# A new order of steps and of PSUM pairs in a latent attention with two local-attention layers behind it

### What is the reference?

```python
x = x + attn(layernorm(x))     # x (2, 1024, 128), 16 heads, rope 64 + nope 32, value 32
# in attn, causal where marked:
a1 = _attn(q, k1, v1, causal=True)      # keys from a 32-wide latent
a2 = _attn(q, ks, vs, causal=False)     # the 32 best tokens by x @ w_imp
a3 = _attn(q, kw, vw, causal=True)      # keys projected from x
out = (g[:, 0] * a1 + g[:, 1] * a2 + g[:, 2] * a3) @ w_proj
x = x + ffn(layernorm(x))      # ffn: two layers, each
#   token shift, qkv, l2norm, rotary, attention of 8 heads in windows of 64,
#   projection, token shift, layernorm, gelu-gated MLP
```

### What does the change do?

Both strings are replaced. Every step stays, in its number and its work; no function changes. In ORDER, the 64 `W` steps stood in 56 runs on TensorE (49 of them single), and now stand in 41 (25 single), counted over the steps in which TensorE takes part. The `W` steps lag a little further behind their `S` steps. The first key and query steps, `ynT`, `gate`, and the 14 `fl` steps stand in another order at the beginning, `b2` steps, `qp`, `kp` and `wp` have moved by a few places, and many steps fill another pair. The order of `later.0` to `later.3` and the steps around them differs at the end; SyncE, which alone executes them, has them after `mt.7` in both. In LAYERS, the steps of the first layer's tiles (0, 1, 2) are interleaved in another way, and so the banks fall differently.

```diff
 ORDER = """
-kA.0:1 qA.0:2 qt.0 ynT.0:0 kB.0:1 qp.0 ql.0 qh.0 qBl.0 kt.0 qB.0:0 wvo.0:2 kl.0 kh.0 kC.0:0 kCl.0 imp.0:2 top.0.0 fl.0 fl.1 mx.0.0.0.2:0 fl.2
-mx.0.1.0.2:1 kp.0 fl.3 fl.4 mx.0.0.0.1:0 mx.0.0.0.0:2 fl.5 mx.0.1.0.0:1 mx.0.1.0.1:0 mx.0.0.1.2:2 fl.6 kp.1 qp.1 mx.0.0.1.1:0 mx.0.1.1.0:1 fl.7
-mx.0.0.1.0:2 mx.0.1.1.2:0 fl.8 mx.0.1.1.1:1 fl.9 gate.0:0 fl.10 mt.0:0 top.0.1 kB.1:1 fl.11 kA.1:0 S.0.0.0:2 fl.12 fl.13 kt.1 S.0.0.1:2 mx.1.1.0.1:1
...
+kA.0:0 qh.0 qA.0:2 qt.0 fl.0 qp.0 kB.0:1 kp.0 qBl.0 ql.0 kCl.0 qB.0:0 kC.0:2 ynT.0:0 kh.0 kt.0 fl.1 fl.2 fl.3 kp.1 kl.0 imp.0:2 gate.0:2 top.0.0 fl.4
+fl.5 wvo.0:2 mx.0.0.0.1:1 mx.0.0.0.2:0 mx.0.1.0.2:1 mx.0.1.0.0:2 mx.0.0.0.0:1 mx.0.1.0.1:0 mx.0.0.1.1:1 mx.0.0.1.2:2 mx.0.0.1.0:1 mx.0.1.1.2:0 fl.6
+mx.0.1.1.0:2 mx.0.1.1.1:1 fl.7 qp.1 mt.0:2 top.0.1 kA.1:0 kB.1:2 fl.8 fl.9 fl.10 kt.1 S.0.0.0:0 fl.11 fl.12 mx.1.0.1.1:2 mx.1.0.1.2:1 fl.13 S.0.0.1:0
...
-mx.3.0.1.0:2 S.2.7.0:1 mx.3.0.0.1:0 W.2.5 S.2.7.1:2 wp.1 mt.3:2 kl.2 qp.4 qB.2:0 qBl.2 b2s.1:1 W.2.6 den.2:2 W.2.7 kC.2:1 S.3.0.0:2 fin.2 S.3.0.1:0
...
-den.6:2 W.6.7 S.7.2.1:2 S.7.3.0:1 W.7.0 S.7.3.1:0 S.7.4.0:2 fin.6 W.7.1 later.2 W.7.2 S.7.4.1:0 S.7.5.0:1 S.7.5.1:0 later.3 S.7.6.0:1 b2s.3:2 b2p.2
-W.7.3 S.7.6.1:1 b2m.3:2 W.7.4 W.7.5 S.7.7.0:1 b2n.3 S.7.7.1:1 b2t.3:0 wp.5 W.7.6 den.7:0 wp.6 W.7.7 fin.7 b2p.3 wp.7
...
+S.6.6.0:0 S.6.6.1:1 S.6.7.0:2 W.6.5 S.6.7.1:1 fin.6 S.7.0.0:2 S.7.0.1:0 S.7.1.0:1 S.7.1.1:2 W.6.6 den.6:0 W.6.7 S.7.2.0:1 S.7.2.1:2 W.7.0 S.7.3.0:1
+S.7.3.1:0 S.7.4.0:2 S.7.4.1:0 W.7.1 W.7.2 W.7.3 W.7.4 later.0 S.7.5.0:2 S.7.5.1:0 S.7.6.0:2 b2s.3:0 b2m.3:0 S.7.6.1:1 W.7.5 S.7.7.0:1 S.7.7.1:2
+b2t.3:1 wp.5 W.7.6 den.7:1 b2p.3 W.7.7 later.1 wp.6 wp.7 later.2 b2n.3 later.3 fin.7
 """
...
 LAYERS = """
-rq.0.0 T.0.0 T.0.1 aq.0.0 rk.0.1 ak.0.1 av.0.1 ak.0.0 T.0.2 ao.0.1 av.0.0 nk.0.1 av.0.2 nk.0.0 rk.0.0 aq.0.1 ak.0.2 nq.0.0 aq.0.2 tq.0.0
-tk.0.0 rq.0.1 tk.0.1 tq.0.1 kn.0.0 ao.0.0 kn.0.1 rq.0.2 nq.0.1 rk.0.2 nk.0.2 s0.0.0 kn.0.2 tq.0.2 s1.0.0 s0.0.1 w0.0.0 e0.0.0 tk.0.2 e1.0.0
...
+T.0.0 T.0.1 aq.0.0 nq.0.0 rq.0.0 ak.0.1 ak.0.0 T.0.2 nk.0.1 aq.0.2 rk.0.1 rk.0.0 av.0.0 tq.0.0 nk.0.0 rq.0.2 ak.0.2 av.0.2 ao.0.2 aq.0.1 kn.0.0 tk.0.0
+kn.0.1 nk.0.2 av.0.1 rq.0.1 rk.0.2 tq.0.2 s0.0.0 tk.0.1 tq.0.1 e0.0.0 nq.0.1 s1.0.0 e1.0.0 kn.0.2 ao.0.1 s1.0.1 w0.0.0 s0.0.1 tk.0.2 w1.0.0 p0.0.0
...
 """
```

More of the change, by code:

```diff
@@ L381 @@
 ORDER = """
-kA.0:1 qA.0:2 qt.0 ynT.0:0 kB.0:1 qp.0 ql.0 qh.0 qBl.0 kt.0 qB.0:0 wvo.0:2 kl.0 kh.0 kC.0:0 kCl.0 imp.0:2 top.0.0 fl.0 fl.1 mx.0.0.0.2:0 fl.2
-mx.0.1.0.2:1 kp.0 fl.3 fl.4 mx.0.0.0.1:0 mx.0.0.0.0:2 fl.5 mx.0.1.0.0:1 mx.0.1.0.1:0 mx.0.0.1.2:2 fl.6 kp.1 qp.1 mx.0.0.1.1:0 mx.0.1.1.0:1 fl.7
-mx.0.0.1.0:2 mx.0.1.1.2:0 fl.8 mx.0.1.1.1:1 fl.9 gate.0:0 fl.10 mt.0:0 top.0.1 kB.1:1 fl.11 kA.1:0 S.0.0.0:2 fl.12 fl.13 kt.1 S.0.0.1:2 mx.1.1.0.1:1
-top.0.2 S.0.1.0:2 S.0.1.1:0 mx.1.0.1.2:2 top.0.3 S.0.2.0:1 S.0.2.1:0 W.0.0 W.0.1 mx.1.1.1.0:1 S.0.3.0:0 kept.0.0 W.0.2 mx.1.0.0.0:2 S.0.3.1:0
@@ L386 @@
[L386 to L393, removed]
@@ L394 @@
-mx.3.0.1.0:2 S.2.7.0:1 mx.3.0.0.1:0 W.2.5 S.2.7.1:2 wp.1 mt.3:2 kl.2 qp.4 qB.2:0 qBl.2 b2s.1:1 W.2.6 den.2:2 W.2.7 kC.2:1 S.3.0.0:2 fin.2 S.3.0.1:0
-S.3.1.0:2 S.3.1.1:1 kCl.2 S.3.2.0:0 S.3.2.1:2 mx.4.1.0.2:1 W.3.0 b2m.1:0 kp.4 W.3.1 mx.4.1.0.0:1 S.3.3.0:2 S.3.3.1:0 qp.5 mx.4.1.0.1:1 W.3.2
-mx.4.0.0.1:2 S.3.4.0:0 S.3.4.1:1 mx.4.0.0.2:2 S.3.5.0:0 mx.4.0.1.1:1 S.3.5.1:2 mx.4.0.1.0:0 mx.4.1.1.0:1 S.3.6.0:2 mx.4.1.1.2:0 W.3.3 S.3.6.1:2 b2n.1
-mx.4.0.0.0:1 S.3.7.0:0 S.3.7.1:2 mx.4.1.1.1:0 W.3.4 mx.4.0.1.2:1 b2t.1:2 W.3.5 wp.2 mt.4:0 b2p.1 qA.3:1 qt.3 kp.5 den.3:0 W.3.6 W.3.7 b2s.2:2
@@ L398 @@
[L398 to L405, removed]
@@ L406 @@
-S.6.5.1:1 S.6.6.0:2 W.6.3 mt.7:0 S.6.6.1:1 later.0 S.6.7.0:0 W.6.4 later.1 S.6.7.1:1 W.6.5 W.6.6 S.7.0.0:2 S.7.0.1:0 S.7.1.0:1 S.7.1.1:0 S.7.2.0:1
-den.6:2 W.6.7 S.7.2.1:2 S.7.3.0:1 W.7.0 S.7.3.1:0 S.7.4.0:2 fin.6 W.7.1 later.2 W.7.2 S.7.4.1:0 S.7.5.0:1 S.7.5.1:0 later.3 S.7.6.0:1 b2s.3:2 b2p.2
-W.7.3 S.7.6.1:1 b2m.3:2 W.7.4 W.7.5 S.7.7.0:1 b2n.3 S.7.7.1:1 b2t.3:0 wp.5 W.7.6 den.7:0 wp.6 W.7.7 fin.7 b2p.3 wp.7
+kA.0:0 qh.0 qA.0:2 qt.0 fl.0 qp.0 kB.0:1 kp.0 qBl.0 ql.0 kCl.0 qB.0:0 kC.0:2 ynT.0:0 kh.0 kt.0 fl.1 fl.2 fl.3 kp.1 kl.0 imp.0:2 gate.0:2 top.0.0 fl.4
@@ new lines @@
+fl.5 wvo.0:2 mx.0.0.0.1:1 mx.0.0.0.2:0 mx.0.1.0.2:1 mx.0.1.0.0:2 mx.0.0.0.0:1 mx.0.1.0.1:0 mx.0.0.1.1:1 mx.0.0.1.2:2 mx.0.0.1.0:1 mx.0.1.1.2:0 fl.6
+mx.0.1.1.0:2 mx.0.1.1.1:1 fl.7 qp.1 mt.0:2 top.0.1 kA.1:0 kB.1:2 fl.8 fl.9 fl.10 kt.1 S.0.0.0:0 fl.11 fl.12 mx.1.0.1.1:2 mx.1.0.1.2:1 fl.13 S.0.0.1:0
+S.0.1.0:2 W.0.0 top.0.2 mx.1.1.1.0:1 S.0.1.1:2 S.0.2.0:0 S.0.2.1:2 S.0.3.0:0 top.0.3 mx.1.1.0.1:2 kept.0.0 kh.1 kept.0.1 W.0.1 W.0.2 S.0.3.1:1
+S.0.4.0:2 S.0.4.1:1 S.0.5.0:0 S.0.5.1:1 S.0.6.0:0 mx.1.0.0.0:2 qA.1:1 W.0.3 W.0.4 rank.0:2 qt.1 mx.1.1.1.2:0 W.0.5 sel.0:2 qh.1 mx.1.0.1.0:0 selv.0:2
@@ new lines @@
+S.0.6.1:1 mx.1.0.0.2:0 mx.1.0.0.1:2 S.0.7.0:1 mx.1.1.0.2:0 S.0.7.1:1 mx.1.1.0.0:2 mx.1.1.1.1:1 selk.0:0 W.0.6 mt.1:1 gate2.0 selw.0:2 selr.0 qB.1:1
+qBl.1 selh.0 kC.1:2 ql.1 den.0:0 b2s.0:1 S.1.0.0:0 S.1.0.1:2 S.1.1.0:1 S.1.1.1:0 kCl.1 W.0.7 kl.1 b2m.0:1 S.1.2.0:2 S.1.2.1:0 qp.2 fin.0 wps.0
+S.1.3.0:1 W.1.0 b2n.0 W.1.1 W.1.2 mx.2.0.0.2:2 S.1.3.1:0 S.1.4.0:1 mx.2.1.0.1:2 S.1.4.1:0 mx.2.0.0.0:1 mx.2.0.0.1:2 kp.2 S.1.5.0:0 b2t.0:1 W.1.3
+mx.2.0.1.0:2 S.1.5.1:0 S.1.6.0:1 S.1.6.1:2 kp.3 mx.2.1.0.2:0 S.1.7.0:1 S.1.7.1:2 mx.2.1.0.0:0 mx.2.0.1.2:1 W.1.4 mx.2.1.1.2:2 mx.2.1.1.1:1 wp.0
@@ new lines @@
+mx.2.1.1.0:0 mx.2.0.1.1:1 den.1:2 W.1.5 W.1.6 W.1.7 mt.2:1 kA.2:2 kB.2:1 kt.2 b2p.0 fin.1 S.2.0.0:0 S.2.0.1:2 S.2.1.0:0 qA.2:2 S.2.1.1:1 S.2.2.0:0
+qt.2 S.2.2.1:1 S.2.3.0:0 S.2.3.1:1 mx.3.1.1.2:2 mx.3.0.0.0:0 W.2.0 W.2.1 mx.3.1.0.1:2 wp.1 S.2.4.0:1 qp.3 mx.3.0.0.2:2 W.2.2 mx.3.1.0.2:0 qh.2
+S.2.4.1:1 S.2.5.0:2 mx.3.0.1.1:0 S.2.5.1:1 S.2.6.0:2 mx.3.1.0.0:0 mx.3.1.1.1:2 S.2.6.1:1 mx.3.1.1.0:0 W.2.3 W.2.4 mx.3.0.1.0:2 S.2.7.0:1 mx.3.0.0.1:0
+kh.2 mx.3.0.1.2:2 S.2.7.1:1 qB.2:0 W.2.5 mt.3:2 b2s.1:1 W.2.6 den.2:0 ql.2 qBl.2 kC.2:1 S.3.0.0:2 S.3.0.1:0 W.2.7 S.3.1.0:2 S.3.1.1:1 S.3.2.0:0
@@ new lines @@
+S.3.2.1:2 W.3.0 kCl.2 kl.2 fin.2 b2m.1:0 mx.4.1.0.0:1 S.3.3.0:2 S.3.3.1:0 qp.4 mx.4.1.0.1:2 mx.4.1.0.2:1 S.3.4.0:0 W.3.1 W.3.2 mx.4.0.0.1:2 S.3.4.1:1
+S.3.5.0:0 mx.4.0.0.2:2 mx.4.0.1.1:1 W.3.3 S.3.5.1:0 S.3.6.0:2 mx.4.0.1.0:1 mx.4.1.1.0:0 b2n.1 kp.4 S.3.6.1:2 S.3.7.0:1 S.3.7.1:2 mx.4.1.1.2:1
+mx.4.1.1.1:0 W.3.4 qp.5 W.3.5 b2t.1:1 mx.4.0.0.0:2 W.3.6 mx.4.0.1.2:0 b2p.1 wp.2 mt.4:0 den.3:2 qA.3:1 W.3.7 fin.3 b2s.2:2 qt.3 S.4.0.0:0 S.4.0.1:2
+mx.5.0.0.1:1 mx.5.0.0.0:0 qh.3 S.4.1.0:2 S.4.1.1:1 kp.5 mx.5.1.0.2:0 S.4.2.0:2 kA.3:1 S.4.2.1:2 mx.5.1.1.2:0 wp.3 mx.5.0.0.2:2 W.4.0 W.4.1 S.4.3.0:1
@@ new lines @@
+b2m.2:0 mx.5.1.1.1:2 W.4.2 kB.3:1 S.4.3.1:2 S.4.4.0:0 kt.3 S.4.4.1:2 S.4.5.0:0 mx.5.1.0.0:1 mx.5.0.1.2:2 W.4.3 W.4.4 kh.3 mx.5.1.0.1:0 S.4.5.1:1
+mx.5.0.1.1:2 mx.5.1.1.0:0 S.4.6.0:1 mx.5.0.1.0:2 S.4.6.1:0 S.4.7.0:1 mt.5:2 qB.3:0 S.4.7.1:1 W.4.5 kC.3:2 S.5.0.0:1 den.4:0 W.4.6 W.4.7 ql.3 qp.6
+qBl.3 S.5.0.1:0 S.5.1.0:1 S.5.1.1:2 S.5.2.0:1 kl.3 b2n.2 S.5.2.1:0 kCl.3 mx.6.0.0.0:1 fin.4 mx.6.0.0.1:2 S.5.3.0:0 mx.6.1.0.1:1 W.5.0 W.5.1 W.5.2 kp.6
+mx.6.1.0.0:0 mx.6.1.0.2:1 S.5.3.1:2 S.5.4.0:0 wp.4 mx.6.1.1.0:2 S.5.4.1:1 mx.6.0.1.2:0 mx.6.0.1.0:2 mx.6.1.1.2:1 S.5.5.0:0 mx.6.0.0.2:2 mx.6.1.1.1:0
@@ new lines @@
+S.5.5.1:1 mx.6.0.1.1:2 W.5.3 S.5.6.0:0 S.5.6.1:2 mt.6:0 S.5.7.0:1 S.5.7.1:2 b2t.2:1 W.5.4 W.5.5 qp.7 W.5.6 S.6.0.0:0 S.6.0.1:1 den.5:2 W.5.7 S.6.1.0:0
+fin.5 S.6.1.1:1 S.6.2.0:2 S.6.2.1:0 mx.7.1.0.2:1 mx.7.0.0.2:2 W.6.0 W.6.1 W.6.2 mx.7.0.0.0:1 mx.7.1.0.1:0 S.6.3.0:2 S.6.3.1:1 mx.7.0.0.1:2 S.6.4.0:0
+mx.7.1.1.1:1 mx.7.1.1.0:2 S.6.4.1:0 kp.7 mx.7.0.1.0:1 mx.7.1.0.0:2 S.6.5.0:0 mx.7.1.1.2:1 mx.7.0.1.2:2 W.6.3 W.6.4 mx.7.0.1.1:0 S.6.5.1:1 b2p.2 mt.7:1
+S.6.6.0:0 S.6.6.1:1 S.6.7.0:2 W.6.5 S.6.7.1:1 fin.6 S.7.0.0:2 S.7.0.1:0 S.7.1.0:1 S.7.1.1:2 W.6.6 den.6:0 W.6.7 S.7.2.0:1 S.7.2.1:2 W.7.0 S.7.3.0:1
@@ L1077 @@
 LAYERS = """
-rq.0.0 T.0.0 T.0.1 aq.0.0 rk.0.1 ak.0.1 av.0.1 ak.0.0 T.0.2 ao.0.1 av.0.0 nk.0.1 av.0.2 nk.0.0 rk.0.0 aq.0.1 ak.0.2 nq.0.0 aq.0.2 tq.0.0
-tk.0.0 rq.0.1 tk.0.1 tq.0.1 kn.0.0 ao.0.0 kn.0.1 rq.0.2 nq.0.1 rk.0.2 nk.0.2 s0.0.0 kn.0.2 tq.0.2 s1.0.0 s0.0.1 w0.0.0 e0.0.0 tk.0.2 e1.0.0
-nq.0.2 s1.0.1 p0.0.0 e1.0.1 w1.0.0 s1.0.2 p1.0.0 w1.0.1 e0.0.1 o0.0.0 o1.0.0 w0.0.1 e1.0.2 s0.0.2 p1.0.1 c.0.0 w1.0.2 e0.0.2 p0.0.1 o1.0.1
-sh.0.0 rs.0.0 p1.0.2 w0.0.2 ln.0.0 o0.0.1 ao.0.2 o1.0.2 p0.0.2 mt.0.0 c.0.1 g.0.0 o0.0.2 a.0.0 sh.0.1 c.0.2 ln.0.1 rs.0.1 out.0.0 sh.0.2
@@ L1082 @@
[L1082 to L1085, removed]
@@ L1086 @@
-c.1.2 rs.1.1 ln.1.0 sh.1.1 sh.1.2 mt.1.0 ln.1.1 rs.1.2 mt.1.1 g.1.0 ln.1.2 mt.1.2 a.1.0 g.1.1 a.1.1 g.1.2 a.1.2 out.1.0 out.1.1 out.1.2
+T.0.0 T.0.1 aq.0.0 nq.0.0 rq.0.0 ak.0.1 ak.0.0 T.0.2 nk.0.1 aq.0.2 rk.0.1 rk.0.0 av.0.0 tq.0.0 nk.0.0 rq.0.2 ak.0.2 av.0.2 ao.0.2 aq.0.1 kn.0.0 tk.0.0
+kn.0.1 nk.0.2 av.0.1 rq.0.1 rk.0.2 tq.0.2 s0.0.0 tk.0.1 tq.0.1 e0.0.0 nq.0.1 s1.0.0 e1.0.0 kn.0.2 ao.0.1 s1.0.1 w0.0.0 s0.0.1 tk.0.2 w1.0.0 p0.0.0
```

(7 more changed lines are left out.)

### What does the profiler show before the change?

One profiled execution on the slowest core, in us unless ns is written; L12 is line 12 of the kernel. 1 busy time (PEld: TensorE's weight loads), 2 busy tenths in 40 slices (PEclk: granted clock), 3 DMA queues, 4 the chain that ended last, 5 costly groups with the idle time before them and its releaser, 6 DMA issues. The chain is left out here.

```text
span 465.4 us, 7754 instructions; the slowest of 8 cores (462.8 to 465.4 us)
## 1 busy us (share of the span) xinstructions
PE 404.5 (87%) x2541; PEld 288.6 (62%) x2541; DVE 324.7 (70%) x793; ACT 218.4 (47%) x462; POOL 251.1 (54%) x222
## 2 busy tenths in 40 slices
...
GB/s 203 201 153 35 204 201 38 0 2 0 5 201 46 191 38 1 13 204 24 138 102 2 13 204 25 100 140 20 249 81 16 18 41 0 1 2 35 25 0 18
...
## 3 DMA queue, kind: packets, MB, share of 16 engines
...
...
## 5 line engine op out<-in xcount | busy, mean ns | idle before, releaser
L852 POOL TENSOR_TENSOR psum<-psum,prs 128x712 f32<-128x712 f32 (+2 forms) x96 | 148.3, 1559 | 11.5 <-ACT prs L771 7.5
L771 ACT ACTIVATE prs<-ps 128x712 f32<-128x712 f32 (+2 forms) x128 | 89.1, 697 | 128.0 <-PE ps L617 113.9
L922 DVE TENSOR_REDUCE whole<-ps 128x1 f32<-128x768 f32 (+2 forms) x84 | 80.3, 956 | 31.9 <-PE ps L596 30.6
L849 POOL TENSOR_TENSOR psum<-prs 128x712 f32<-128x712 f32 x16 | 28.2, 1777 | 88.3 <-ACT prs L771 53.7
L615 PE MATMUL ps<-qp,kH 128*128 128x356 f32 (+1 forms) x128 | 46.2, 361 | 6.8 <-DVE ks L894 2.3
L633 PE MATMUL ps<-prs,cN 128*32 128x356 f32 (+2 forms) x256 | 46.5, 448 | 1.7 <-POOL prs L838 1.7
L633 PE MATMUL ps<-prs,V 128*32 128x356 f32 (+2 forms) x256 | 46.5, 449 | 0.0
L617 PE MATMUL ps<-qp,kH 128*128 128x356 f32 (+1 forms) x128 | 41.0, 320 | 0.0
L617 PE MATMUL ps<-qp,kp 128*128 128x356 f32 (+1 forms) x128 | 40.9, 320 | 0.0
L616 PE MATMUL ps<-qp,kp 128*128 128x356 f32 (+1 forms) x128 | 40.9, 320 | 0.0
L615 PE MATMUL ps<-qp,kp 128*128 128x356 f32 (+1 forms) x128 | 40.9, 319 | 0.0
...
## 6 DMA issues: line engine op xcount, KB each, us to landing
...
```

Of the source, the lines that this page charges most:

```text
L771: act.activation(prs[:, n % NPR, :, lo:], pair(k)[:, :, lo:NQ], ACT.Exp).then_inc(free[k], 1)
L849: pool.tensor_tensor(psum[b][:, e, :, lo:], prs[:, nth(u, 0, e) % NPR, :, lo:], tile[:, :, lo:], ALU.add).then_inc(S(f"summed{e}"), 1)
L852: pool.tensor_tensor(psum[b][:, e, :, lo:], psum[b][:, e, :, lo:], tile[:, :, lo:], ALU.add).then_inc(S(f"summed{e}"), 1)
L922: dve.tensor_reduce(whole[:, n, j:j + 1], scores[:, 0:2 * w - P], AX.X, ALU.max).then_inc(S("open_keys"), 1)
```

### How fast was the old version?

| what | before |
|---|---|
| median of 3 runs | 467.77 us (465.24 to 468.3) |
| span of the profiled execution | 465.4 us (cores 462.8 to 465.4) |
| PE busy | 404.5 us, 87% |
| VectorE busy | 324.7 us, 70% |
| GpSimd busy | 251.1 us, 54% |
| ScalarE busy | 218.4 us, 47% |
| slowest core, mean granted TensorE clock | 0.956 |

### Faster or slower?

About level: a run takes 0.41% more time than it did.

| | before | after |
|---|---|---|
| median of 20 runs each | 466.92 us (464.19 to 469.84) | 468.78 us (466.37 to 477.11) |
| ratio after to before | | 1.0041, 95% interval 1.0022 to 1.0060 |
| span of the profiled execution | 465.4 us | 467.1 us (cores 461.8 to 467.1) |
| mean of the eight spans in it | 464.1 us | 463.9 us |

The changed kernel is slower by 0.4%, 1.9 us.

What follows compares the result with a forecast made beforehand. The prediction took TensorE to set the pace in the middle of the attention (busy 38.85 of 40 us). Savings of 3 + 1.5 + 0.5 = 5 us off 467.8 gave 462.8 us, 8 in 10 between 457 and 470 us.

Steps and rivals of the forecast that it cites:

- second term: TensorE's idle stretches in the attention (80 to 110, 335 to 365 us): moving selection, gate and pairs there saves 1.5 us net.
- first term: Attention, TensorE: going in and out of a run of W steps costs about 0.2 us; 15 runs fewer save 3 us.
- third term: Local-attention layers, where TensorE waits 6.0 us for scaled keys from VectorE: the new interleaving saves 0.5 us.
- The rival named in the prediction: Attention: grouped W steps hold exponent buffers longer, ScalarE then TensorE wait, 0.3 us at each of 16 groups, 5 us.

### Why was the prediction wrong?

**The outcome.** The forecast was 462.8 us, about 5 us faster, as the sum of three terms: 3 us for fewer runs of 32-column value matmuls (`W` steps), 1.5 us for waits in two stretches of the attention, 0.5 us for the layers. The measured ratio is 1.0041, 1.9 us slower. The main cause is the new beginning of the attention, up to the scores of the second pair of heads. With the old beginning put back and everything else new, the kernel took 465.7 us, ratio 0.9969 (0.9940 to 0.9998), against 468.8 us, ratio 1.0041 (1.0022 to 1.0060), with the new one. That is 3.1 us, more than the whole slowdown.

By the mean of the eight cores' spans, 462.7 us before and 464.0 us after, the three parts are: the new layers alone bring 2.1 us (460.6 us), the new body of the attention on top of them brings no gain that stands out of the noise (461.1 us, and a ratio of 0.9969 with and without it), and the new beginning costs 2.9 us (464.0 us).

**The step that failed** is the second term. It credited 1.5 us for moving "the selection, the gate and the pairs" in the stretches where TensorE was idle, net of what it may make worse. It took idle time and a low clock for room to gain, without asking what the new order puts ahead of the waits there and behind them. From the first key matmul to the scores of pair 1 TensorE is idle for 13.4 us before and 13.3 us after. What grew is its time at half clock, from 15.9 to 30.8 us. The runs show three things:

- The gate stands ahead of the row maxima and waits 3.0 us on core 4 for a pair that VectorE frees late, and two filler steps (`fl`, matmuls whose result nobody reads) and the `wvo` matmuls wait behind it. The first row maximum started 3.1 us later behind the first key matmul. With the gate and `wvo` moved back it started as early as before.
- The `fl` matmuls no longer stood between the row maxima, and those ran partly at half clock: 8.2 us in place of 3.0 in that stretch. In the changed kernel itself the stretch was still 1.0 us shorter than before. The missing fillers show when the gate is moved back: with one filler step among the row maxima it was 15.8 us at half clock, and the kernel got slower (ratio 1.0085); with seven, as before, it was 2.9 us, and the ratio 0.9996. So the gate's place and the fillers' together cost 0.9 us of mean span (464.0 to 463.1 us). How much of it is due to each is open, since the fillers alone were not put back.
- Two score steps ahead of the rank matmuls made GpSimd sum while VectorE made the selection matrix: eight small comparisons took 4.3 us in place of 1.9 us. TensorE waited for them and was at half clock for 16.6 us of that stretch in place of 7.7. With these two steps moved back alone the stretch fell from 55.1 to 52.4 us. The clock had fallen before the comparisons began, as it did in the kernel before. What the two steps changed is how long it stayed down, and whether that is due to the collision or to TensorE's lack of these two steps' matmuls behind the rank is not separated.

With all three undone the mean span was 461.3 us, as with the whole old beginning (461.1 us), against 464.0 us. Together they account for the loss.

**The first term failed too, though its saving is there.** It said 0.2 us for each run of `W` steps fewer, 3 us in all, "all of it on TensorE's path". From the scores of pair 1 to the last score, TensorE makes 47 runs before and 34 after. That stretch without TensorE's idle time, and without half of the time at half clock, is 213.4 us before and 210.7 us after (mean of eight cores). That is 2.7 us for 13 runs, 0.21 us each (an estimate, as the time at half clock is taken off by half). The other traces agree: 213.5 us in the one other with 47 runs, and 210.5 to 210.8 us in the five others with 34 or 33. A trace of the changed kernel shows two `W` steps in one run, with rounds about 0.30 us apart throughout (core 4, in order of time):

```profile
86.04 0.36 PE L596 MATMUL ps<-kH,qp 96*128 96x448 f32 x1
86.33 0.49 PE L633 MATMUL ps<-prs,cN 128*32 128x356 f32 x1
...
86.66 0.46 PE L633 MATMUL ps<-prs,cN 128*32 128x356 f32 x1
...
86.95 0.46 PE L633 MATMUL ps<-prs,cN 128*32 128x356 f32 x1
...
87.25 0.46 PE L633 MATMUL ps<-prs,cN 128*32 128x356 f32 x1
...
87.67 0.43 PE L615 MATMUL ps<-qp,kH 128*128 128x356 f32 x1
```

The step out to the next 128-column matmul costs 0.42 us from start to start, once for two `W` steps. The Trainium skill's page "TensorEngine Tiling (Array Packing)", section "Key Properties", says that a change of the tiling mode drains TensorE; the trace agrees, with the 0.21 us per run above.

In the time of the whole kernel this gain does not show. The kernel with the old beginning and the new body and layers (465.7 us, mean span 461.1) is no faster than the one with the new layers alone (465.6 us by the mean of its times, mean span 460.6). Their traces differ by 0.7 us behind the start of pair 1's scores up to the layers (235.0 against 235.7 us). In the trace of the former, idle time of TensorE in the body was 11.2 us in place of 10.3, and time at half clock 5.1 in place of 2.6 us. One wait has grown. The totals of TensorE's waits in the body of the changed kernel, core 4, are headed by:

```profile
PE ps L642 <- POOL psum L852: 4.8, 3, 3.0
```

It was 1.7 us before. The denominator of pair 4 now stands ahead of two `W` steps and waits 3.0 us for GpSimd's last sum. That this wait and the half clock near 265 us behind it eat the rest of the gain is read from the traces; no run tested it.

**The third term, the layers, was too small.** It credited 0.5 us. The new layers alone measured 2.1 us by the mean span and 2.8 us in the trace (103.1 to 100.3 us), with a ratio of 0.9969 (0.9934 to 1.0004). TensorE's wait for scaled keys, the row that the term rested on, fell from 6.0 to 2.9 us, while one for GpSimd came up from 0.8 to 2.8 us. From the totals of TensorE's waits in the layers, slowest core of the changed kernel:

```profile
PE ps L1206 <- DVE f_turned L1431: 2.9, 3, 1.3
PE ps L1206 <- POOL f_turned L1372: 2.8, 3, 1.4
```

TensorE's idle time in the layers did not fall (19.3 us before, 20.0 us with the new layers alone, mean of eight cores); its time at half clock did, from 13.3 to 7.1 us. The term also took VectorE's chain for one "whose work stays". The work stays, but its duration does not. Line 1427 of the kernel, twelve small `tensor_tensor` instructions of VectorE, reads as follows on the slowest core before and then after (durations min/median/max in ns):

```profile
L1427 DVE TENSOR_TENSOR f_ss<-f_ss,f_floor x12: 166/738/2507, 368.0 to 431.1; 128x8 f32<-128x8 f32 x12
```

```profile
L1427 DVE TENSOR_TENSOR f_ss<-f_ss,f_floor x12: 166/168/1237, 368.8 to 435.0; 128x8 f32<-128x8 f32 x12
```

In sum they took 8.1 us before and 4.6 us with the new layers alone (mean of eight cores). Each of the long ones ends within 0.03 us of the end of a GpSimd instruction. It looks like the collision of the selection once more, but here the new order has less of it. That it makes the layers shorter is read from the traces and was not tested alone.

**The rival named in the prediction**, exponent buffers held longer by `W` steps in groups so that ScalarE and then TensorE wait, came true only in small. In the body, on core 4, TensorE's wait for ScalarE's exponent ahead of a score step is 1.0 us in all, as before, but ahead of a row-maximum step it rose from 0.5 to 1.4 us, and 0.3 us stands ahead of a transposition of the maxima, where the prediction had 5 us for this rival. Idle time from pair 1's scores to the last score is 10.5 us in place of 10.4.
